# Four of sixteen attention batches moved behind the first experts, beside the middle stage

**Profiler page.** One profiled execution on the slowest core, in us unless ns is written; L12 is line 12 of the kernel. 1 busy time (PEld: TensorE's weight loads), 2 busy tenths in 40 slices (PEclk: granted clock), 3 DMA queues, 4 the chain that ended last, 5 costly groups with the idle time before them and its releaser, 6 DMA issues.

```text
span 660.8 us, 15192 instructions
## 1 busy us (share of the span) xinstructions
PE 602.2 (91%) x4762; PEld 496.5 (75%) x4762; DVE 445.6 (67%) x1839; ACT 370.7 (56%) x905; POOL 425.6 (64%) x484
## 2 busy tenths in 40 slices
PE   7987999999999999999999269788999799999996
PEld 4765677777777777689888258777999699999972
DVE  6489877888877778637887394956777244434458
ACT  6654788888888878763334275523555533333322
POOL 8365568868888888826776492467777146666620
PEclk9967999999999999999999755999999799999999
DMA  8534645445554455537778410062111258888357
GB/s 262 160 98 150 203 144 162 149 145 172 166 157 150 156 159 161 184 93 219 235 236 246 144 48 1 1 210 85 55 60 54 72 159 236 263 251 261 100 174 228
DMA packets 67998, 102.57 MB, mean 155 GB/s; under 512 B 9328, under 2 KB 45680, under 8 KB 67920
## 3 DMA queue, kind: packets, MB, share of 16 engines
q1 hardware_dynamic: 58016, 76.81, 39.8%
q0 software_dynamic: 7168, 16.40, 7.0%
q10 hardware_dynamic: 2736, 8.41, 3.2%
HBM read 68.40 MB, written 33.18 MB: 154 GB/s over the span
## 4 chain that ended last, share of the span: by engine, by line
PE 69%; DVE 16%; DMA 5%; issue 3%; POOL 3%; ACT 3%; SPq 0%; DVEq 0%; ACTq 0%; POOLq 0%
PE a_p_s L1655 7%; PE a_p_s L1678 4%; PE a_p_s L704 4%; DMA a_stacks<-parts 4%; PE a_p_o L732 4%; PE a_p_t L717 4%; PE a_p_t L719 3%; PE a_p_t L718 3%; PE a_p_t L1718 3%; PE a_p_misc L1667 2%; PE a_p_qk L1667 2%; PE a_p_t L1655 2%; PE a_p_s L795 2%; PE a_p_o L736 2%; PE a_p_t L810 2%
## 5 line engine op out<-in xcount | busy, mean ns | idle before, releaser
L1054 DVE CUSTOM_DVE_ANT_0 a_high<-a_p_s,f_shared 128x256 f32<-128x256 f32 x168 | 70.5, 420 | 31.5 <-PE a_p_s L705 31.1
L1575 POOL DMA_INDIRECT tok<-a_e_ws,a_stacks x64 | 61.9, 968 | 45.8 <-DVE a_e_ws L1899 33.0
L1350 POOL TENSOR_TENSOR a_high<-a_high,a_top 128x768 f32<-128x768 f32 x42 | 61.8, 1470 | 34.3 <-DVE a_top L1054 34.0
L962 ACT ACTIVATE a_prob_more<-a_p_t 128x384 f32<-128x384 f32 x128 | 63.1, 495 | 30.4 <-PE a_p_t L719 28.7
L704 PE MATMUL a_p_s<-a_stacks 72*128 72x256 bf16 x256 | 72.4, 284 | 8.4 <-DVE a_top L1054 6.2
L1568 POOL DMA_INDIRECT slots<-k_xn,k_pos x64 | 64.9, 1014 | 22.4 <-issue 18.6
L1891 DVE TENSOR_TENSOR a_e_ws<-a_p_s,a_e_ws 128x512 f32<-128x512 f32 (+1 forms) x39 | 25.1, 644 | 65.2 <-ACT a_e_ws L1797 65.2
L1393 POOL DMA_INDIRECT tok<-a_fill,a_e_ids x39 | 38.9, 998 | 30.0 <-DVE a_fill L1281 18.9
L705 PE MATMUL a_p_s<-a_stacks 72*128 72x128 bf16 x256 | 57.0, 223 | 0.0
L1655 PE MATMUL a_p_s<-a_fill,a_stacks 128*128 128x256 f32 (+1 forms) x236 | 54.5, 368 | 0.0
L1350 POOL TENSOR_TENSOR f_cos_sin<-f_cos_sin,a_top 128x768 f32<-128x768 f32 x22 | 32.3, 1469 | 29.7 <-DVE a_top L1054 29.5
(11 more groups left out here) (335 smaller groups left out, 1841.7 us busy)
## 6 DMA issues: line engine op xcount, KB each, us to landing
a_stacks<-parts SPq DMA_DIRECT2D x64, 288.0 KB
a_stacks<-in_W SPq DMA_DIRECT2D x39, 384.0 KB, 3.9
a_e_ws<-in_W SPq DMA_DIRECT2D x23, 514.0 KB
slots<-a_fill ACTq DMA_DIRECT2D x19, 432.0 KB, 2.5
parts<-a_part SPq DMA_DIRECT2D x32, 192.0 KB, 2.5
a_stacks<-slots SPq DMA_DIRECT2D x29, 144.0 KB, 3.2
a_fill<-slots SPq DMA_DIRECT2D x19, 144.0 KB, 2.4
k_x<-in_x SPq DMA_DIRECT2D x8, 256.0 KB, 4.5
```

Of the source, the lines that this page charges most:

```text
L962: act.activation(prob[m % 2][x], p_t[n % 2][:, 0:S + P], ACT.Exp, scale=-1.0).then_inc(s["prob_ok"], 1)
L1054: dve.tensor_tensor_reduce(out=out[:, x, :], in0=p_s[n % banks][:, cols], in1=bias_q[:, h, at], scale=-1.0, scalar=3.0e38, op0=ALU.add, op ...
L1350: pool.tensor_tensor(arg[:, 0:subtracted, :], arg[:, 0:subtracted, :], top[r][:, t, 0:subtracted].unsqueeze(2).to_broadcast([P, subtracted ...
L1575: pool.indirect_dma_start(D["tok1"], bass.IndirectOffsetOnAxis(ap=x_in[r][:, k, P:P + 1].bitcast(I32), axis=0), y_out[r][:, k, :], None).t ...
```

**Old kernel.**

| | us |
|---|---|
| median of 3 runs | 666.03 |
| lowest, highest | 660.19, 666.17 |
| span of the profiled execution | 660.8 |
| TensorE busy in it | 602.2 (91%) |
| VectorE busy in it | 445.6 (67%) |
| ScalarE busy in it | 370.7 (56%) |
| GpSimd busy in it | 425.6 (64%) |

**Computes.**

```python
xn = layernorm(x)
s = L0_attn(xn)              # 16 heads of 8, causal, relative bias; proj, + residual, layernorm(ln_g, ln_b)
g = silu(L0_ffn(xn))         # top-1 of 8 experts: gelu(x W1 + b1) W2 + b2, width 512
x = x + s * g
xn = layernorm(x)
s = L1_attn(xn)              # one head of 128, xpos rotation, softmax, times 0.9**|n-m|
g = silu(L1_ffn(xn))         # top-2 of 8 experts + shared: (x W1) * silu(x W3) @ W2, width 256
x = x + s * g
```

**Patch.** The 64 rounds of heads are split. 48 rounds (twelve batches) run first, then the 23 expert tiles, then the remaining 16 rounds. The scatter to expert slots is spread over fewer rounds, and the fills of the slot tables come earlier. The expert outputs are gated before they are sent: ScalarE takes tanh(y/2), VectorE multiplies (tanh + 1) by y, and the factor 0.5 is applied in the later addition, so the middle has no silu of its own. A fourth output buffer is used. The expert hidden buffers lie over other tiles. Of the eight token groups of the middle, seven are multiplied (GpSimd), added, measured, shifted (VectorE), and normalised (ScalarE) inside the 16 later rounds, four are also turned there; the eighth follows behind the heads. All shared tiles but three then run in the middle (13), the second layer has none of its own before its attention, and three instead of five run late. The pacing of the second layer's scatter by the attention's progress is removed.

```diff
-SHARED0 = 6
+SHARED0 = 13
-LATE = 5
+LATE = 3
+YRING = 4
+BEFORE = 12
+CLOSED = BEFORE // 2
+ADDED_AT = (4, 5, 7, 8, 10, 11, 15)
+CLOSED_AT = (12, 13)
+TURNED_AT = 12
+LAST_TURNED, LAST_GATED, RANKED, WEIGHTS_AT = 4, 5, 7, 8
...
+        def e_tanh_half(act, i):
+            n = pieces(ORDER0, i)
+            act.wait_ge(s["e_sum_ok"], i + 1)
+            wait_if(act, s["e_y_ok"], i - 1)
+            act.activation(e_tanh[i % 2][:, 0:n, :], e_y_out[i % YRING][:, 0:n, :], ACT.Tanh, scale=0.5
+                           ).then_inc(s["e_tanh_ok"], 1)
...
+        def e_gate_twice(dve, i):
+            n = pieces(ORDER0, i)
+            of = e_y_out[i % YRING][:, 0:n, :]
+            dve.wait_ge(s["e_tanh_ok"], i + 1)
+            dve.scalar_tensor_tensor(out=of, in0=e_tanh[i % 2][:, 0:n, :], scalar=1.0, in1=of, op0=ALU.add, op1=ALU.mult
+                                     ).then_inc(s["e_y_ok"], 1)
...
+        def heads_d(dve, groups):
...
+                for x in range(QUAD):
...
+                    if n + 2 < last:
+                        row_max(dve, n + 2, x)
...
+                    if x == 0 and j - 1 in ADDED_AT:
+                        m.shift_x(dve, ADDED_AT.index(j - 1))
+                    if j in ADDED_AT and x == 1:
+                        m.add(dve, ADDED_AT.index(j))
+                    if j in ADDED_AT and x == 2:
+                        m.measure_x(dve, ADDED_AT.index(j))
+                    if j in ADDED_AT and x == 3:
+                        m.aggregate(dve, ADDED_AT.index(j))
+                    if (j, x) == (CLOSED_AT[0], 1):
+                        measure(dve, CLOSED)
+                    if (j, x) == (CLOSED_AT[1], 1):
+                        close(dve, CLOSED)
...
+        def heads_p(pool, groups):
...
+                if n + 2 < last:
+                    subtract_max(pool, n + 2)
...
+                if j in ADDED_AT[0:6]:
+                    m.inverse_std(pool, ADDED_AT.index(j))
+                if j + 1 in ADDED_AT:
+                    more = ADDED_AT.index(j + 1)
+                    pool.wait_ge(s["s_ok"], GT * (more + 1))
+                    m.multiply(pool, more)
...
+        def heads_a(act, groups):
...
+                    if j - 1 in ADDED_AT:
+                        m.normalise(act, ADDED_AT.index(j - 1), x)
+                    if j >= TURNED_AT and x == 1:
+                        m.copy_xt(act, j - TURNED_AT)
...
+            heads(pe, range(before_experts))
+            weigh(pe, before_experts - 1)
             e_turn(pe, 0)
             e_turn(pe, 1)
             e_up(pe, 0)
...
             for i in range(2, e_tiles):
                 e_tile(pe, i)
-            tensor_m(pe)
+            heads(pe, range(before_experts, last))
+            weigh(pe, last - 1)
+            m.turn(pe, 4)
+            turn_o(pe, B - 1)
+            m.turn(pe, 5)
+            turn_on(pe, B - 1)
+            project_o(pe, B - 1)
+            m.turn(pe, 6)
+            for g in range(NG - 1):
+                m.router(pe, g)
+            pe.wait_ge(s["max_ok"], 2 * QUAD * last)
+            pe.wait_ge(s["y_ok"], B)
+            m.tensor(pe)
             tensor_2(pe)
...
+            normalise(dve, B - 1)
+            m.shift_x(dve, 6)
+            residual(dve, B - 1)
+            measure(dve, NG - 1)
+            close(dve, NG - 1)
+            dve.wait_ge(s["s_ok"], NT)
+            m.multiply_here(dve, NG - 1)
+            m.add(dve, NG - 1)
+            m.measure_x(dve, NG - 1)
+            m.aggregate(dve, NG - 1)
+            m.shift_x(dve, NG - 1)
+            m.vector(dve)
             vector_2(dve)
```

More of the change, by code:

```diff
@@ L30 @@
 XRING = 3
-SHARED0 = 6
+YRING = 4
+SHARED0 = 13
 XROW = P + 16
 WCOLS1 = 6 * P
-LATE = 5
+LATE = 3
 WHOLE = 2
-LEAD = 8
-BY_DVE = (0, 4)
-BY_POOL = tuple(g for g in range(NG) if g not in BY_DVE)
+BY_POOL = NG - 1
 TOPS = 4
@@ L218, in tensor, with normalise @@
                 up(pe, i + 1)
-            if i == 2:
+            if i == LAST_TURNED:
+                turn(pe, NG - 1)
+            if i == LAST_GATED:
+                router(pe, NG - 1)
+            if i == RANKED:
                 rank(pe)
             down(pe, i)
[L223 to L228, removed]
+    def normalise(act, g, k):
+        t = GT * g + k
         act.wait_ge(s["shift_ok"], g + 1)
-        for t in range(GT * g, GT * (g + 1)):
-            act.activation(R.xn[:, t, 0:P], R.x[:, t, :], ACT.Identity, bias=shift[:, t:t + 1],
-                           scale=R.rstd[:, t:t + 1]).then_inc(s["xn_ok"], 1)
+        act.activation(R.xn[:, t, 0:P], R.x[:, t, :], ACT.Identity, bias=shift[:, t:t + 1],
+                       scale=R.rstd[:, t:t + 1]).then_inc(s["xn_ok"], 1)
     def copy_xt(act, g):
         act.wait_ge(s["turned"], g + 1)
-        act.activation(R.xt[:, GT * P * g:GT * P * (g + 1)], p_x[g % 2][:], ACT.Copy).then_inc(s["xt_ok"], 1)
+        act.activation(R.xt[:, GT * P * g:GT * P * (g + 1)], p_x[g][:], ACT.Copy).then_inc(s["xt_ok"], 1)
     def keep_logits(act):
@@ L255, in scalar @@
     def scalar(act):
[L256 to L264, removed]
         read_up(act, 0)
-        keep_logits(act)
         for i in own:
@@ L269, in scalar @@
                 read_up(act, i + 1)
+            if i == LAST_TURNED - 1:
+                for k in range(GT):
+                    normalise(act, NG - 1, k)
+            if i == LAST_TURNED:
+                copy_xt(act, NG - 1)
+            if i == LAST_GATED + 1:
+                keep_logits(act)
             read_y(act, i)
-            if i == 1:
+            if i == WEIGHTS_AT:
                 for n in range(2):
@@ L287, in inverse_std, with hidden, multiply_here, add @@
                            ALU.pow).then_inc(s["rstd_ok"], 1)
-    def gpsimd(pool):
[L290 to L298, removed]
+    def hidden(pool, i):
+        u = i % 2
+        pool.wait_ge(s["read_ok"], 2 * (i + 1))
+        wait_if(pool, s["down_ok"], i - 1)
+        pool.tensor_tensor(hid[u][:], lin[u][:], pre[u][:], ALU.mult).then_inc(s["hid_ok"], 1)
+    def gpsimd(pool):
+        hidden(pool, 0)
+        hidden(pool, 1)
+        inverse_std(pool, NG - 1)
+        for i in range(2, SHARED0):
+            hidden(pool, i)
+    def multiply_here(dve, g):
+        dve.wait_ge(y_in[g], 16)
+        dve.tensor_tensor(y[:, group(g), :], y[:, group(g), :], R.s[:, group(g), :], ALU.mult
+                          ).then_inc(s["dve_prod"], 1)
+    def add(dve, g):
+        if g < BY_POOL:
+            dve.wait_ge(s["pool_prod"], g + 1)
+        else:
+            dve.wait_ge(s["dve_prod"], g - BY_POOL + 1)
+        dve.scalar_tensor_tensor(out=R.x[:, group(g), :], in0=y[:, group(g), :], scalar=0.5, in1=R.x[:, group(g), :],
+                                 op0=ALU.mult, op1=ALU.add).then_inc(s["x_ok"], 1)
+    def measure_x(dve, g):
+        dve.wait_ge(s["x_ok"], g + 1)
+        for t in range(GT * g, GT * (g + 1)):
+            dve.bn_stats(stats[:, t, :], R.x[:, t, :]).then_inc(s["stats_ok"], 1)
+    def aggregate(dve, g):
+        dve.wait_ge(s["stats_ok"], GT * (g + 1))
+        for t in range(GT * g, GT * (g + 1)):
+            dve.bn_aggr(R.mean_var[:, t, :], stats[:, t, :]).then_inc(s["mv_ok"], 1)
+    def shift_x(dve, g):
+        dve.wait_ge(s["rstd_ok"], g + 1)
+        dve.scalar_tensor_tensor(out=shift[:, group(g)], in0=R.mean_var[:, group(g), 0], scalar=-1.0,
+                                 in1=R.rstd[:, group(g)], op0=ALU.mult, op1=ALU.mult
+                                 ).then_inc(s["shift_ok"], 1)
     def vector(dve):
@@ L435, in first_half @@
     quads, args, banks = H // QUAD, 3, 3
-    last = B * quads
+    last, before_experts = B * quads, BEFORE * quads
     subtracted = EXP_FIRST
@@ L543, in first_half @@
         y = p_misc[:, S:2 * S].rearrange("p (t d) -> p t d", t=2)
-        tables_m, sync_m, tensor_m, scalar_m, gpsimd_m, vector_m = middle(R, D, f, sem_m, sem, m)
+        middle(R, D, f, sem_m, sem, m)
         sync_2, tensor_2, scalar_2, gpsimd_2, vector_2 = second(R, D, f, m, sem_m, sem.again())
@@ L617, in _ @@
             sp.dma_start(R.rb[:], wide("rb", E)).then_inc(s["c_in"], 16)
-            for b in range(B):
+            for b in range(BEFORE + 2):
                 spill(sp, b)
@@ L623, in _ @@
                     sp.dma_start(R.w_x1[:], D["w_x1"]).then_inc(s["w_x1_in"], 16)
-            sp.wait_ge(s["owned"], 1)
-            for i in range(e_ahead):
-                e_load_w(sp, i)
+                if b == BEFORE // 2:
+                    sp.wait_ge(s["owned"], 1)
+                    for i in range(e_ahead):
+                        e_load_w(sp, i)
             sp.wait_ge(R.scattered, 16 * NT)
@@ L637, in _ @@
                 sp.wait_ge(fill_sent[u], 16 * len(range(u, FILLS0 + FILLS1, 2)))
[L638 to L643, removed]
+            for r in range(YRING):
+                sp.wait_ge(R.arrived[r], landed_all(ORDER0, YRING, r))
+            m.load_y(sp, 0)
+            m.load_y(sp, 1)
+            for b in range(BEFORE + 2, B):
```

(241 more changed lines are left out.)

163 lines of the change are left out of this document (70 added, 93 removed).

**Effect.** Run time went up by 9.8%.

The changed kernel takes 726.93 us (median of 4; 725.51 to 733.82), beside 663.52 us for the kernel before (660.19 to 666.17): the ratio is 1.0977, with a 95% interval of 1.0912 to 1.1043. The change makes the kernel slower by about 63 us. The profiled execution has a span of 723.8 us; TensorE is busy for 622.7 us of it (86%), VectorE for 445.2 (62%), ScalarE for 379.2 (52%), GpSimd for 431.6 (60%). The work of VectorE, ScalarE and GpSimd is within 9 us of what it was. TensorE runs the same 4,762 products but is busy for 20.5 us longer, and its mean granted clock is 0.925 instead of 0.950 of full speed. The rest is waiting.

The account below looks back on a forecast made before the run. The prediction took the kernel to be bound by the TensorE queue with one hole in it. 29 us won, less 18 for stretched rounds and 2 for smaller costs, left about 9 us: 657 us forecast, between 645 and 670.

Parts of the forecast that it names:

- a hole in the middle stage: TensorE waits from 368 to 400 us, then half clock until 408; sixteen rounds of heads fill it, winning at most 29 us.
- longer rounds: Last sixteen rounds of heads: moved additions and statistics, 18.6 us of VectorE against 15.4 free, stretch them by 16 to 20 us.
- the rest: Doubled gate on expert outputs, shared tiles waiting for routing, fewer late shared tiles: together 2 to 3 us lost.
- half-clock work: In the hole, 21.8 us of TensorE work at clock 0.50 would take 10.9 us at full clock.
- The strongest way to the other side: Later rounds: lockstep engines lengthen eight groups' rounds, 32 to 47 us against 29, about 676 us; slower by over 1%: 0.20.

**Why the prediction was wrong.**

The prediction was 657 us, slightly faster than before: 29 us won by filling a hole in the middle stage, in which TensorE stood idle or ran at half clock, less 18 us for longer rounds and 2 for the rest. The kernel took 726.93 us, 63 us more than before.

- **The main cause is the gate in the expert tiles, which the prediction put at a share of 2 to 3 us.** It priced the two added instructions (tanh on ScalarE, a multiply on VectorE) as work. They are a link in a chain: a tile's rows can only be sent once VectorE has gated them, which it does one turn after it has written the plain result. Behind those sends GpSimd's queue has the reciprocal root that VectorE needs to close a token group's layernorm, and the copies of row numbers on which the next loads of rows and weights depend. VectorE then waits for the root (19.0 us in six closings, 3.7 us before), and the next tile's bias, gelu and products wait for VectorE; TensorE's unnamed waits ahead of the up products, by their times waits for weights, grew from 0.4 to 10.3 us. The expert stage went from 81.2 to 118.9 us, some 11 us of it because TensorE's products ran at a mean granted clock of 0.89 instead of 1.00. With the sends put a turn back in GpSimd's queue, so that root and copies stand ahead of them, and nothing else changed, the kernel took 705.13 us, 21.8 us less. With the gate left out it took 694.23 us (one execution), 32.7 us less: the gate with this order accounts for half of the 63 us lost. It does not account for the wrong direction alone, as the kernel without the gate is still 32 us slower than the one before.
- **What the hole gives was set too high, 29 us.** The prediction counted all of TensorE's idle time and all of its half-clock work as won. Moving the additions into the rounds shortened the middle by 19.8 us (86.7 to 66.9 us), which 18 us of longer rounds pay back: the kernel with the additions behind the rounds is as fast (ratio 1.0997 against 1.0977). The half-clock work was not won: the 56 router products still ran at clock 0.50, for 11.6 us, and the granted clock fell in the expert tiles and the rounds as well, where it had been 1.00. Against the kernel before, the middle is 11.4 us shorter, with two shared tiles more in it.
- **The size of the stretching of the last sixteen rounds was right, its reason in part.** The prediction said 16 to 20 us, because VectorE has no room there and the steps wait for one another. The rounds took 79.0 us against some 58. With the additions moved behind the rounds they took 60.9 us, so 18 us of it is the additions. But VectorE was busy for only 58.9 of the 79.0 us; what stretched the rounds is more likely the handing on from engine to engine, which no run separates from the load on VectorE.
- **Two smaller losses were not foreseen.** TensorE waits 9.1 us for the first expert rows, whose load is issued behind a load of the attention (batch 13's stack); in the kernel as changed that wait is not a cost by itself, for with the rows loaded first it moved to a later tile and the time stayed at 725.78 us. And the second attention no longer covers its scatter: GpSimd's 64 sends used to begin 14 us ahead of the attention's first projection and now begin 0.9 us ahead, because GpSimd multiplies for thirteen shared tiles first instead of six. The sends (first and last start, of each kernel):

before:

```profile
L1568 POOL DMA_INDIRECT slots<-k_xn,k_pos x64: 954/966/1479, 431.3 to 515.2; - x64
```

after, with TensorE's wait at the end of that attention:

```profile
L1692 POOL DMA_INDIRECT slots<-k_xn,k_pos x64: 955/968/1458, 497.6 to 581.5; - x64
```

```profile
PE a_p_o L1755 <- DMA a_stacks<-slots: 10.7, 1, 10.7
```

TensorE stands for 10.7 us before the second layer's first expert tile, and the stretch is 8.8 us longer. This was read from the traces and not tried.
- The strongest way to the other side that the prediction named was that each of the eight groups lengthens its round in full, 32 to 47 us in all, with the time at 676 us. The rounds lengthened by about 21 us; it looked at the moved additions and not at the stage that had got a new link. The first 48 rounds also take 5.7 us more; that the scatter packed into fewer rounds does it was not tried.

With the sends a turn later and the expert rows loaded first together the kernel took 700.41 us, 38 us above the kernel before measured beside it (662.24 us). By its trace the middle is 11 us shorter than before, and what is left over is in the last rounds (21 us more), the expert tiles (11 us), the first rounds (9.5 us) and the second attention (9 us).

**What to carry to other kernels.**

An instruction added between a result and its consumer is priced by the queue in which the consumer stands: look at what is issued behind that consumer on the same engine, and who waits for that. Here 22 us hung on whether six roots of about 1.05 us and the copies of row numbers, 0.2 us each, stood before or behind a tile's row sends. And work hidden beside a stage whose other engines are three quarters full can give back what it saves: here 19.8 us saved in the middle stood against 18 us of longer rounds.

**What was unexpected of the hardware.**

ScalarE alternated gelu and tanh through the whole expert stage with one table load, at 245.05 us. In the changed kernel's groups from 245 to 350 us, the only load stands beside 44 gelus and the tanhs:

```profile
L936 ACT ACTIVATE k_xt<-k_s 128x512 f32<-128x512 f32 (+1 forms) x22 | 12.3, 572 | 17.1 <-DVE k_s L1335 17.1
L936 ACT ACTIVATE k_xt<-k_xt 128x512 f32<-128x512 f32 (+1 forms) x22 | 12.3, 572 | 38.1 <-DVE k_xt L1335 38.1
...
L943 ACT ACTIVATE a_prob_more<-a_fill 128x256 f32<-128x256 f32 (+1 forms) x16 | 6.1, 382 | 0.9 <-DVE a_fill L1348 0.9
...
L936 ACT ACT_TABLE_LOAD x1 | 1.3, 1283 | 0.0
```

The Trainium skill, page "ScalarE: Activation LUTs", section "Table sets: the hidden batching unit", lists tanh beside exp and sigmoid and does not name it beside gelu; this trace shows that the two need no load between them. The same page of the Trainium skill, section "What ACT_TABLE_LOAD costs", gives a load as about 1283 ns, and the trace agrees (1283 ns).

TensorE's clock was at 0.50 (1.2 GHz) from 440 to 450 us although the engine was busy for all of these 10 us, with the router's products of eight columns. It had fallen between 436 and 438 us; in the 6 us up to then TensorE had been busy for 3.7 us, with no gap over 1.3 us. It rose again among the shared tiles, between 454 and 456 us. In the kernel before, the same products ran at 0.50 behind an idle stretch of over 8 us, so that stretch had looked like the reason; here the clock fell without one. What made it fall was not tried.
